# Attention as one straight program of 16 steps, with row loads split by head

### What is the reference?

```python
x = L0_attn_a_x                                     # (4, 2048, 256) float32
x = x + _L0_attn_a_ref(_layernorm(x, axis=-1), ...) # 16 heads of 16, each query sees keys within 32 positions
x = x + _L0_ffn_ref(_layernorm(x, axis=-1), ...)    # one 256 x 256 product, scale, bias
x = x + _L0_attn_b_ref(_layernorm(x, axis=-1), ...) # 16 heads of 16, causal, positions added to q and k
x = x + _L0_ffn_ref(_layernorm(x, axis=-1), ...)

# inside each attention, per batch and head
scores = jnp.einsum('bhqd,bhkd->bhqk', q, k) * scale
scores = jnp.where(mask, scores, -inf)
attn = jax.nn.softmax(scores, axis=-1)
out = jnp.einsum('bhqk,bhkd->bhqd', attn, v)
```

### What was edited?

Each attention phase becomes one block of straight code over 17 rounds (round -1 has only the maxima of step 0, round 15 only the scores and values of step 15); the loop, the barriers between its rounds and the waits for all transfers at their ends are gone. Semaphores now count over the whole phase, and buffers are chosen by step modulo 3. The addresses are constants. The load of step 0 moves out of the set-up block, where it stood ahead of the masks, to the head of the new block. Each row block of q or k is loaded by four transfers, one per head (16 rows of 4096 bytes), in place of one over four heads: 48 transfers for a step in place of 12.

```diff
-ROW_LOADS = len(Q_BLOCKS) + len(K_BLOCKS)
+ROW_LOADS = HG * (len(Q_BLOCKS) + len(K_BLOCKS))
...
                 for i, part in enumerate(blocks):
-                    src = scr["qk"][which].rearrange("o h d p s -> (o h) d p s")[bass.ds(step * HG, HG), :, part, :]
-                    sp.dma_start(dst[i:ROWS:len(blocks), buf, :, PAD:PAD + S],
-                                 src.rearrange("j d s -> d j s")).then_inc(arrived, 16)
+                    for j in range(HG):
+                        src = scr["qk"][which].rearrange("o h d p s -> (o h) d p s")[step * HG + j, :, part, :]
+                        sp.dma_start(dst[i:ROWS:len(blocks), buf, j, PAD:PAD + S], src).then_inc(arrived, 16)
...
             @block.sync
             def _(sp):
-
-                load(sp, 0, 0, qk_in[0])
                 if windows:
...
+        def slots():
+
+            return [(n, n // U - 1, n % U) for n in range((STEPS + 1) * U + 2)]
...
+                load(sp, 0, 0, qk_in[0])
+                sp.wait_ge(qk_in[0], 16 * ROW_LOADS)
                 for n, k, u in slots():
 
-                    if k < K and loads[k] is not None:
-                        if u == 0 and exp and k:
-
-                            sp.wait_ge(s_done, 2 * k * U)
-                            if k >= 2:
-                                sp.wait_ge(pv_done, (k - 1) * U)
-                        (qk_step, qk_buf), (v_step, v_buf) = loads[k]
-                        if u < 2:
-                            load(sp, qk_step, qk_buf, qk_in[k], operands=(u,))
-                        if u == 2:
-                            load_v(sp, v_step, v_buf, v_in[k])
+                    if u == 0 and 0 < k < STEPS:
+
+                        sp.wait_ge(s_done, 2 * k * U)
+                        if k >= 2:
+                            sp.wait_ge(pv_done, (k - 1) * U)
+                    if u < 2 and k + 2 < STEPS:
+                        load(sp, k + 2, (k + 2) % BUFS, qk_in[(k + 2) % BUFS], operands=(u,))
+                    if u == 2 and k + 1 < STEPS:
+                        load_v(sp, k + 1, (k + 1) % BUFS, v_in[(k + 1) % BUFS])
...
-                if n_low:
-                    fetch(n_low - 1)
-
-                for k in range(K):
-                    if loads[k] is not None:
-                        sp.wait_ge(qk_in[k], 16 * ROW_LOADS)
-                        sp.wait_ge(v_in[k], 16 * V_LOADS)
-                    if maximum:
-                        for g in range(QG):
-                            sp.wait_ge(low_in[k][g], 16)
-                if exp:
-                    for i in range(2):
-                        sp.wait_ge(out_done[i], 16 * OUTS * K)
+                for i in range(2):
+                    sp.wait_ge(out_done[i], 16 * OUTS * STEPS)
...
-        with nc.Block() as block:
-            part_of_program([0], [((1, 1), (0, 0))], block, exp=False)
-        m.barrier_and_clear()
-
-        with nc.Fori(0, LOOPS) as i:
-            with nc.Block() as block:
-                part_of_program([BUFS * i + k for k in range(BUFS)],
-                                [(((BUFS * i + k + 2) % STEPS, (k + 2) % BUFS), (BUFS * i + k + 1, (k + 1) % BUFS))
-                                 for k in range(BUFS)], block)
-            m.barrier_and_clear()
-
-        with nc.Block() as block:
-            part_of_program([STEPS - 1], [None], block, maximum=False)
         m.barrier_and_clear()
```

More of the change, by code:

```diff
@@ L41 @@
 BUFS = 3
-LOOPS = (STEPS - 1) // BUFS
 Q_BLOCKS = [0, 1, 0, 1, 2, 0]
 K_BLOCKS = [0, 0, 1, 1, 0, 2]
-ROW_LOADS = len(Q_BLOCKS) + len(K_BLOCKS)
+ROW_LOADS = HG * (len(Q_BLOCKS) + len(K_BLOCKS))
 UPPER, LOWER = 0, 1
@@ L711, in attention_phase @@
         low_kept = [m.sem(f"low_kept{i}") for i in range(LOWS)]
-        low_in = [[m.sem(f"low_in{k}{g}") for g in range(QG)] for k in range(BUFS)]
+        low_in = [[m.sem(f"low_in{k}_{g}") for g in range(QG)] for k in range(BUFS)]
         out_done = [m.sem(f"out_done{i}") for i in range(2)]
@@ L724, in load @@
                 for i, part in enumerate(blocks):
-                    src = scr["qk"][which].rearrange("o h d p s -> (o h) d p s")[bass.ds(step * HG, HG), :, part, :]
-                    sp.dma_start(dst[i:ROWS:len(blocks), buf, :, PAD:PAD + S],
-                                 src.rearrange("j d s -> d j s")).then_inc(arrived, 16)
+                    for j in range(HG):
+                        src = scr["qk"][which].rearrange("o h d p s -> (o h) d p s")[step * HG + j, :, part, :]
+                        sp.dma_start(dst[i:ROWS:len(blocks), buf, j, PAD:PAD + S], src).then_inc(arrived, 16)
         def load_v(sp, step, buf, arrived):
-            src = scr["v"].rearrange("s (t c) -> t s c", t=STEPS)[bass.ds(step, 1)]
+            src = scr["v"].rearrange("s (t c) -> s t c", t=STEPS)[:, step]
             for i, first in enumerate((0, WQ) if windows else (PAD,)):
@@ L735, in load_v @@
                 sp.dma_start(dst.rearrange("p u j c -> p u (j c)"),
-                             src[:, first:first + S].rearrange("o (u p) c -> p (o u) c", p=P)).then_inc(arrived, 16)
+                             src[first:first + S].rearrange("(u p) c -> p u c", p=P)).then_inc(arrived, 16)
         with nc.Block() as block:
@@ L756, in _ @@
                 sp.wait_ge(ones_in, 16 * HG)
-                sp.wait_ge(qk_in[0], 16 * ROW_LOADS)
             @block.vector
@@ L775, in attention_phase @@
         m.barrier_and_clear()
[L777 to L825, removed]
@@ new lines, in slots, with exp_at, turned_in, copied_in @@
+        def slots():
+            return [(n, n // U - 1, n % U) for n in range((STEPS + 1) * U + 2)]
+        def exp_at(k):
+            return 0 <= k < STEPS
+        def turned_in(n):
+            return [(k, g) for k in range(STEPS) for g in range(QG) if k * U + turn_at[g] == n]
+        def copied_in(n):
+            return [(k, g) for k in range(STEPS) for g in range(QG) if (k + 1) * U + last_unit[g] + 1 == n]
+        def arrivals(k):
+            return k // BUFS + 1
+        order = []
@@ new lines, in attention_phase @@
+        for n, k, u in slots():
+            todo = [(k + 1, "job", i) for i in jobs_at[u]] if k + 1 < STEPS else []
+            after = min(2, (len(todo) + 1) // 2) if k >= 0 else 0
+            before = len(todo) - after
+            if exp_at(k):
+                order.append((k, "scores", (u, 0)))
+            order += todo[:(before + 1) // 2]
+            if exp_at(k):
+                order.append((k, "scores", (u, 1)))
+            order += todo[(before + 1) // 2:before]
+            if 0 <= n - U - 1 < STEPS * U:
+                order.append(((n - U - 1) // U, "values", (n - U - 1) % U))
+            order += todo[before:]
+            order += [(x, "turn_top", g) for x, g in turned_in(n)]
@@ new lines, in attention_phase, with bank_of, wait_bank @@
+        ring = [x for x in order if x[1] in ("job", "turn_top")]
+        place = {x: n for n, x in enumerate(ring)}
+        reads_before = {}
+        for n, x in enumerate(ring):
+            reads_before[n] = reads_before.get(n - 1, {"job": 0, "turn_top": 0}) | {
+                x[1]: reads_before.get(n - 1, {"job": 0, "turn_top": 0})[x[1]] + 1}
+        def bank_of(*use):
+            return m_bank[place[use] % M_RING]
+        def wait_bank(pe, *use):
+            n = place[use] - M_RING
+            if n >= 0:
+                what = ring[n][1]
+                pe.wait_ge({"job": m_free, "turn_top": low_done}[what], reads_before[n][what])
@@ L827, in _ @@
+        with nc.Block() as block:
             @block.sync
@@ L834, in fetch @@
                     sp.wait_ge(low_kept[n % LOWS], 16 * (n // LOWS + 1))
-                    sp.dma_start(QA[ROWS:ROWS + PARTS, max_buf[k], :, PAD + g * GW:PAD + (g + 1) * GW],
-                                 scr["low"][n]).then_inc(low_in[k][g], 16)
+                    sp.dma_start(QA[ROWS:ROWS + PARTS, k % BUFS, :, PAD + g * GW:PAD + (g + 1) * GW],
+                                 scr["low"][n % (BUFS * QG)]).then_inc(low_in[k % BUFS][g], 16)
+                load(sp, 0, 0, qk_in[0])
+                sp.wait_ge(qk_in[0], 16 * ROW_LOADS)
                 for n, k, u in slots():
-                    if k < K and loads[k] is not None:
-                        if u == 0 and exp and k:
-                            sp.wait_ge(s_done, 2 * k * U)
-                            if k >= 2:
-                                sp.wait_ge(pv_done, (k - 1) * U)
-                        (qk_step, qk_buf), (v_step, v_buf) = loads[k]
-                        if u < 2:
-                            load(sp, qk_step, qk_buf, qk_in[k], operands=(u,))
-                        if u == 2:
-                            load_v(sp, v_step, v_buf, v_in[k])
+                    if u == 0 and 0 < k < STEPS:
[6 more added lines that the diff above has]
+                        load_v(sp, k + 1, (k + 1) % BUFS, v_in[(k + 1) % BUFS])
                     for _ in turned_in(n):
```

(85 more changed lines are left out.)

### Where does the old version spend its time?

How to read it: one execution, slowest core, us unless ns; L and a number is a source line. 1 busy time by engine, 2 the same in 40 slices (tenths; PEclk the granted TensorE clock), 3 DMA queues, 4 the chain that set the end, 5 groups by cost and what they waited for, 6 DMA issues and landing times. The chain is left out here.

```text
span 3168.0 us, 62539 instructions
## 1 busy us (share of the span) xinstructions
PE 2685.0 (85%) x22340; PEld 1376.8 (43%) x22404; DVE 2116.9 (67%) x6687; ACT 1702.1 (54%) x2375; POOL 478.0 (15%) x1074
## 2 busy tenths in 40 slices
PE   5865667664899958999899999999899989998678
PEld 4753455543799812333233323333333323332168
DVE  4435567653566457888688877888688868884056
ACT  4651334333466601666566666666566656666523
POOL 3541111111555410000000000000000000000043
PEclk9986888887899955999899999999899989999889
DMA  5567778774775452022112202220220221020184
GB/s 196 192 201 160 167 150 183 153 164 109 227 232 173 165 139 49 5 56 56 38 21 56 52 9 53 56 52 5 57 52 18 43 56 42 16 56 9 43 246 154
DMA packets 284615, 309.81 MB, mean 98 GB/s; under 512 B 124717, under 2 KB 236625, under 8 KB 284249
## 3 DMA queue, kind: packets, MB, share of 16 engines
q1 hardware_dynamic: 284280, 305.48, 38.0%
HBM read 199.45 MB, written 105.66 MB: 96 GB/s over the span
## 5 line engine op out<-in xcount | busy, mean ns | idle before, releaser
L985 ACT ACTIVATE causal_probs<-causal_s_bank 128x1024 f32<-128x1024 f32 (+3 forms) x1280 | 1090.6, 894 | 538.0 <-PE causal_s_bank L911 342.5
L1032 DVE TENSOR_REDUCE causal_part<-causal_m_bank 128x1 f32<-128x512 f32 x1536 | 1012.7, 686 | 182.2 <-PE causal_m_bank L954 171.9
L954 PE MATMUL causal_m_bank<-causal_KA,causal_QA 96*128 96x512 bf16 (+3 forms) x2560 | 820.2, 366 | 49.6 <-PEq L116 31.4
L911 PE MATMUL causal_s_bank<-causal_QA,causal_KA 99*128 99x512 bf16 (+3 forms) x2560 | 718.6, 352 | 59.3 <-issue 41.3
L938 PE MATMUL causal_o_bank<-causal_probs,causal_V 128*17 128x512 f32 (+3 forms) x5120 | 595.6, 537 | 0.4 <-ACT causal_probs L985 0.4
L1029 DVE CUSTOM_DVE_ANT_0 causal_junk<-causal_m_bank,causal_mask_q 128x128 bf16<-128x128 f32 (+3 forms) x1024 | 484.3, 483 | 148.1 <-PE causal_m_bank L954 148.1
L954 PEld LDWEIGHTS causal_m_bank<-causal_KA,causal_QA 96*128 96x128 bf16 x2560 | 213.1, 98 | 742.1 <-DVE causal_part L1032 343.4
L1021 DVE CUSTOM_DVE_ANT_0 window_junk<-window_m_bank,window_mask_q 128x192 bf16<-128x192 f32 x1024 | 295.0, 354 | 179.4 <-PE window_m_bank L951 174.9
L911 PEld LDWEIGHTS causal_s_bank<-causal_QA,causal_KA 99*128 99x128 bf16 x2560 | 244.3, 99 | 275.6 <-issue 60.2
L1054 POOL TENSOR_SCALAR causal_neg<-causal_top 128x16 f32<-128x16 f32 x64 | 16.2, 253 | 1676.3 <-DVE causal_top L1039 1676.3
L985 ACT ACTIVATE window_probs<-window_s_bank 128x1024 f32<-128x1024 f32 x128 | 130.7, 1023 | 234.3 <-PE window_s_bank L906 234.3
(11 more groups left out here) (152 smaller groups left out, 2856.7 us busy)
## 6 DMA issues: line engine op xcount, KB each, us to landing
window_QA<-q_parts SPq DMA_DIRECT2D x102, 256.0 KB, 4.8
window_KA<-k_parts SPq DMA_DIRECT2D x102, 256.0 KB, 6.4
causal_QA<-q_parts SPq DMA_DIRECT2D x102, 256.0 KB, 4.8
causal_KA<-k_parts SPq DMA_DIRECT2D x102, 256.0 KB, 6.6
window_V<-values SPq DMA_DIRECT2D x32, 544.0 KB, 7.3
q_parts<-first_parts SPq DMA_DIRECT2D x32, 384.0 KB, 2.8
k_parts<-first_parts SPq DMA_DIRECT2D x32, 384.0 KB, 3.8
q_parts<-middle_parts SPq DMA_DIRECT2D x32, 384.0 KB, 2.9
```

The lines of the kernel that those rows point to most:

```text
L911: last = pe.matmul(bank[:, off:GW], KA[0:ROWS + PARTS, buf, j, PAD + kb * P:PAD + (kb + 1) * P], QA[0:ROWS + PARTS, buf, j, PAD + g * GW + ...
L954: last = pe.matmul(bank[:, 0:n], q_tile(t), KA[0:ROWS, buf, j, PAD + c * GW:PAD + c * GW + n], start=True, stop=True)
L985: act.activation(probs[:, n_pv % 2, 2 * half:2 * half + 2, off:GW], s_bank[:, n_half % 2, :, off:GW], ACT.Exp, scale=score_scale).then_inc ...
L1032: ins = dve.tensor_reduce(part[:, j, t, c:c + 1], bank[:, 0:n], AX, ALU.max)
```

### How fast was the old version?

| | |
|---|---|
| time, median of 3 runs | 3160.97 us (3159.26 to 3164.11) |
| profiled execution, its own time | 3169.8 us |
| its span | 3168.0 us |
| busy: PE / DVE / ACT / POOL | 2685.0 (85%) / 2116.9 (67%) / 1702.1 (54%) / 478.0 (15%) us |
| instructions in the span | 62539 |
| transfers by the SyncE queue | 284280 packets, 305.48 MB, 38.0% of 16 engines |
| window phase, one loop round (376 to 469 us): PE / DVE / ACT busy | 63.06 / 58.30 / 34.71 us of 93 |
| the same round: granted TensorE clock, DMA share | 0.85, 0.75 |
| causal phase (1542 to 1848 us): PE / DVE / ACT busy | 291.19 / 244.56 / 196.72 us of 306 |
| the same stretch: granted TensorE clock, DMA share | 0.97, 0.20 |
| QA and KA row loads, issue to landing, medians | 4.8 and 6.4 to 6.6 us |

### What happened to the run time?

Slower: a run takes 8.9% more time than it did.

The change made the kernel slower: 3444.18 us (median of 4 runs, 3439.6 to 3450.51) against 3162.54 us (4 runs, 3159.26 to 3164.75) on the same chip, a ratio of 1.0891 with a 95% interval of 1.0873 to 1.0909. The profiled execution has a span of 3448.7 us.

The account below looks back on a forecast made before the run. TensorE and VectorE were taken to bound the causal phase, SyncE's queue and transfers the window phase. From 3161 us, -66 us causal and +3 us window gave 3098 us, between 3062 and 3138 us.

Parts of the forecast that it names:

- the price of an issue: Row loads: 48 issues at 0.327 us take 15.7 us against 9 us for twelve; 2.5 us net a window step.
- the boundaries: Between loop rounds: removing five drains, barriers and refills gives back 79 us in the causal phase, 50 us in the window phase.
- slack in the causal phase: Causal phase: TensorE and VectorE nearly always busy, transfers have slack (DMA share 0.20); the step keeps 105.4 us.
- address arithmetic: Window phase: address arithmetic that goes away takes about 1.5 us off each step.
- the start: Head of each attention phase: step 0's load no longer runs beside the masks; about 13 us lost in each.
- The slower case: Window phase: queue absorbs nothing, maxima return late behind 48 loads, step grows 9 us; kernel 3202 us; chance of slower 0.06.

### Why was the prediction wrong?

The forecast was 3098 us, 2% faster; measured were 3444 us, 8.9% slower.

**The main cause.** The split turns 12 row loads of a step into 48, and each issue holds SyncE's in-order queue about 0.6 us, with rows of 1024 bytes as with rows of 4096. In the changed kernel a window step needs 33.4 us of queue time for its 48 loads alone and takes 48.3 us, while TensorE waits for row maxima whose fetch stands in the same queue (354.3 us in all). With 12 transfers again in the straight program the kernel took 3010.2 us, with 24 it took 3091.2 us, and the split put into the old loop alone took 3612.9 us. With 48 transfers that move a quarter of the bytes it took 3446.2 us, no less than the full ones, so it is the issues and not the data. The window phase lost 316.6 us to the split in this way. In the causal phase, which has queue time to spare, the same issues cost 114.2 us, because one fetch of maxima stands behind them.

**What failed: the price of an issue.** The forecast took 0.327 us for a 16-row load, from the hold of a 16-row store, and so 15.7 us for 48 against 9 us for twelve; with part of that absorbed it put the window step 2.5 us higher. Measured was a hold of 0.589 us and 0.63 us and more from start to start, 30 to 33 us for the 48 loads, and a window step of 47.7 us in place of 28.5, 19.2 us more. Two things were wrong. The price was borrowed from a store from adjacent partitions; with the loads sent to adjacent partitions the hold fell to 0.420 us and the kernel to 3251.2 us. The same store also holds the queue 0.420 us in the changed kernel, and why it held it only 0.327 us before is open. And the hold was taken for the whole cost, while the 9 us of the twelve were counted with the time between issues: four of the very stores took 1.86 us in the kernel before, 0.46 us each. The nearest row was the load itself, 580 ns for 64 rows of 4096 bytes; to assume that a quarter of the rows costs much less was a guess that no row bore out. By an estimate with 0.63 us for each of the 36 added issues, 22.7 us a step, less the 2 us by which the V loads' hold shrank, some 300 us would have stood against the 129 us (79 and 50) that the forecast gave the boundaries, and the forecast on the slower side.

The Trainium skill, page "Perfetto Trace Analysis", section "What "DMA-bound" means", lists the issuing engine's sequencer as a bound of its own, seen as a track solid with transfers, apart from the DMA engines. This trace agrees for the window phase: the queue is full for 48 us a step at a DMA share of 0.45. The same section says that large descriptors are what matter then. Here the measurement differs: rows of 1024 in place of 4096 bytes left the hold at 589 ns and the time at 3446 us, 64 rows in one transfer held the queue as long as 16, and what mattered was the number of transfers.

**What failed: slack in the causal phase.** The forecast said that transfers have slack there (DMA share 0.20), so the step would stay at 105.4 us. It grew to 113.0. A low share of the DMA engines says nothing about one small transfer in the wrong place: the fetch of the third query group's maxima stands behind both row loads, and with 48 issues it went out 34.9 us into the step, when its scores were due after about 32 us. TensorE waited 4.8 us in the step shown and up to 6.0 in others. Moving the same 48 loads behind that fetch brought the step back to 105.4 us and took 98 us off the kernel. The wait is 4.8 of the 7.6 us; most of the rest is TensorE at a lower clock behind it: in the 6 us after the wait the granted clock was 0.64, two 512-column matmuls took 1.03 us where two of that size took 0.61 just before it, and TensorE was busy 106.5 us of a step in place of 104.1. No run varied this part alone.

**What held: the boundaries.** The forecast counted five boundaries (drain, barrier and refill) of 15.7 us in the causal phase, 79 us. With the split undone, that phase ran 80.1 us shorter (1784.8 against 1864.9 us) although its start cost 3 us. Seven blocks have six boundaries; the forecast left out the one behind the maxima of step 0, and it made little difference. For the window phase it counted 50 us and the run showed 72.1 us; the step itself also went from 28.5 to 27.1 us, 22 us over 16 steps, near the 1.5 us a step that the forecast gave to address arithmetic. Whether it is the arithmetic was not tried.

**What was near: the start.** The forecast lost 13 us in each phase because step 0 is loaded after the set-up. Counted from the phase's first transfer, the first maxima began after 44.3 in place of 27.0 us in the window phase, 17 us later, and after 42.8 in place of 24.0 us in the causal one, 19 us later. With twelve transfers it was 29.3 and 26.8 us. Loading step 0 late costs 2 to 3 us, and splitting its load 15 to 16.

**The slower case** that the forecast named, 3202 us, had the mechanism, maxima that come back late behind 48 loads, but allowed 9 us a window step where the trace shows 19 (47.7 against 28.5).

The parts add up: 3010 us with the straight program alone, plus 316.6 us in the window phase (twelve full steps of 20.7 us more, 248, the start, 15, and the first and last steps) and 114.2 us in the causal phase (twelve steps of 7.6 us, 91, the start, 16, and the first and last steps) make 3441 us, and 3444 were measured.

### What carries over to other kernels?

Before a transfer is split, price the issue itself, from the trace of that same transfer and from start to start, and set the sum of a step against what the in-order queue has left; a queue whose issues follow each other almost without a gap, as here at a DMA share of 0.45, is the bound. Small transfers that a waiting engine needs should not stand behind bulk loads in program order: in a phase with room, moving the loads took 98 us off where merging them took 114. When a change has two parts, expect that one may hide the other: here a gain of 5% lay under a loss of 14%.

### What was not expected of the hardware?

- An issue's hold did not follow the rows or bytes moved: 595 ns for 64 rows of 4096 bytes, 593 ns for 32, 589 ns for 16, and 589 ns for 16 rows of 1024 bytes, all to every sixth partition in the straight program; 420 ns for 16 rows to adjacent partitions. Why the spacing costs 170 ns is open.
- The hold of one and the same transfer differed between the loop and the straight program: 538 against 589 ns for the 16-row load, 327 against 420 ns for the store. From start to start the load still took 0.65 to 0.78 us in the loop's rounds of the window phase and 0.63 to 0.72 us in the straight program's steps. What sets this was not tried.
- In the window phase loads to adjacent partitions took 0.51 to 0.59 us from start to start although their median hold was 420 ns, and single holds of up to 2.05 us occur. The first load of that phase, before any other transfer of its block, took 10.99 us for 24 issues, 0.46 us each. What holds the queue back later was not tried.
- TensorE's granted clock in a window step was 0.75 after the change, a mean between its two levels of 1.2 and 2.4 GHz, where it was 0.88 in the same phase of the straight program with twelve transfers; TensorE had sat idle 11.8 and 13.8 us in that step. Its busy time of the step was nearly unchanged (21.85 us, against 21.76 in a step of the kernel before), and with the queue full from end to end the clock did not set the time there.
